# Four-layer GNN on one core: the source rows of two message passes picked on TensorE by one-hots instead of gathered from a table in DRAM

### What is the reference?

```python
def _mpnn_layer(h, efeat, src, dst, W_msg, b_msg, W_app, b_app, residual=True):
    h_src = h[src]
    m = jax.nn.relu(jnp.concatenate([h_src, efeat], axis=-1) @ W_msg + b_msg)
    agg = jax.ops.segment_sum(m, dst, num_segments=h.shape[0])
    h_new = jax.nn.relu(jnp.concatenate([h, agg], axis=-1) @ W_app + b_app)
    if residual:
        h_new = h_new + h
    return h_new
```

### What does the change do?

Early, while the slots are made, TensorE projects every edge's attributes by both message weights at once; the results (128 floats per edge) go to DRAM (`terms`), and GpSimd scatters them with 391 more indirect DMAs into `records_a`, in pair order, in a buffer that was filled with zeros. `records_d` loses its attributes (4 words per record are left). The message passes then go over the 728 tiles of pairs, in 91 groups of eight. The table of source rows stays in SBUF (`message_table`). For each group an identity product puts the edges' own terms into PSUM (one product of 512 columns); for each tile two products with one-hots of the source (made by VectorE for the lower 128 sources of the block, by ScalarE for the upper 128, from a row of source numbers that a DMA broadcasts to all partitions) add the source rows; ScalarE takes the ReLU; one product with a one-hot of the destination adds the messages to their sums. TensorE reads eight offsets from SBUF into registers ahead of the picks and eight ahead of the sums. The gathers, the turning and the projection of attributes leave these two passes. The core of the diff:

```diff
-REC = META + F
+REC = META
...
+MG = 8
+NMG = TP // MG
+MR = 4
+MQ, MREST = NMG // MR, NMG % MR
+LT = -(-TP // P)
...
+        terms = dram("terms", (P * EC, 2 * F))
+        records_a = dram("records_a", (P * TP, 2 * F))
+        low_rows = dram("low_rows", (1, TP * P), BF16)
...
+        message_table = at(9600, (NB + 1) * F).rearrange("p (b d) -> p b d", b=NB + 1)
+        picks = [at(11264 + h * MR * MG * P, MR * MG * P).rearrange("p (s c) -> p s c", s=MR) for h in range(2)]
+        places = at(19456, MR * MG * P).rearrange("p (s j c) -> p s j c", s=MR, j=MG)
+        edge_ring = at(23552, MR * MG * HID).rearrange("p (s j f) -> p s j f", s=MR, j=MG)
+        low_ring = at(27648, MR * MG * P // 2, BF16).rearrange("p (s c) -> p s c", s=MR)
+        relu_ring = at(29696, MR * MG * F).rearrange("p (s c) -> p s c", s=MR)
+        away = at(31744, 2 * MG * P // 2, BF16).rearrange("p (s c) -> p s c", s=2)
...
+            sp.wait_ge(zeros_made, 1)
+            for t in range(0, TP // 2, AFILL):
+                sp.dma_start(term_table[:, t:t + AFILL, :],
+                             zeros[:, :].bitcast(FP32).unsqueeze(1).to_broadcast([P, AFILL, 2 * HID])).then_inc(filled_a, 16)
...
+            for g in range(NTG):
+                n = min(TG, EC - g * TG)
+                sp.wait_ge(own_copied, min(2 * (g + 1), NTH))
+                sp.dma_start(own_terms[:, g * TG:g * TG + n, :], own_out[:, g % TR, 0:n, :]).then_inc(terms_stored[g % TR], 16)
+                if g + TR < NTG:
+                    load_own(g + TR)
...
-                    sp.wait_ge(table_made, g + 1)
-                    sp.dma_start(tables[n].rearrange("(p b) d -> p (b d)", p=P), t64.rearrange("p b d -> p (b d)"))\
-                        .then_inc(table_stored, 16)
-                    with sp.Fori(0, ITERS) as i:
-                        for s in range(RING):
-                            sp.wait_ge(summed, i * RING + (GPP * g + s + 1))
-                            sp.dma_start(attr_ring[:, s, :, :],
-                                         edge_table[:, bass.ds(i * (RING * GRP) + s * GRP, GRP), META:REC])\
...
+                    def load_group(i, s):
+                        q, _ = turn_of(l, s)
+                        g0 = i * MR + (NMG * l + s + 1)
+                        t0 = i * (MR * MG) + s * MG
+                        sp.wait_ge(picked_lo, g0)
+                        sp.wait_ge(picked_hi, g0)
+                        sp.dma_start(low_ring[:, q, :], low_rows[:, t0 * P:(t0 + MG) * P].to_broadcast([P, MG * P]))\
+                            .then_inc(low_in[q], 16)
+                        sp.wait_ge(msg_made, g0)
+                        sp.dma_start(edge_ring[:, q, :, :], tile_terms[:, t0:t0 + MG, :]).then_inc(edge_in[q], 16)
...
+            for s in range(TR):
+                pool.wait_ge(terms_stored[s], 16 * len(range(s, NTG, TR)))
+            pool.wait_ge(filled_a, 16 * (TP // 2 // AFILL))
+            load_terms(0)
+            load_terms(1)
+            for g in range(NTG):
+                pool.wait_ge(term_in[g % TR], 16 * (g // TR + 1))
+                for c in range(g * TG, min((g + 1) * TG, EC)):
+                    m = P if c < COLS else TAIL
+                    nc.gpsimd.indirect_dma_start(
+                        out=records_a, out_offset=bass.IndirectOffsetOnAxis(ap=slot_p[0:m, c:c + 1], axis=0),
+                        in_=term_ring[0:m, g % TR, c - g * TG, :], in_offset=None).then_inc(scattered_a[g % TR], 16)
+                if g + 2 < NTG:
+                    if g:
+                        scattered_terms(pool, g - 1)
+                    load_terms(g + 2)
...
+                for j in range(n):
+                    k = P if u * TH + j < COLS else TAIL
+                    c = (4 + u % 2) * BANK + j * P
+                    last = nc.tensor.transpose(ps[0:F, c:c + k], own_ring[0:k, g % TR, u % 2 * TH + j, :], ident[0:k, 0:k])
...
+            turn_own(0)
+            for u in range(NTH):
+                if u + 1 < NTH:
+                    turn_own(u + 1)
+                pe.wait_ge(ownT_out, u + 1)
+                if u >= 2:
+                    pe.wait_ge(own_copied, u - 1)
+                for j in range(min(TH, EC - u * TH)):
+                    k = P if u * TH + j < COLS else TAIL
+                    c = (6 + u % 2) * BANK + j * HID
+                    last = nc.tensor.matmul(ps[0:k, c:c + HID], ownT[:, u % 2, j * P:j * P + k], w_edge[:, :], start=True,
+                                            stop=True, skip_group_check=True)
...
-            def sum_group(n, i, s):
-                w = load_blocks(i, s)
-                pe.wait_ge(att_relu, i * RING + (GPP * (n - (NPASS - 2)) + s + 1))
-                pe.wait_ge(sel_ready, i * RING + (GPP * GATHERS.index(n) + s + 1))
-                sum_tiles(n, s, w, 0, GRP).then_inc(summed, 1)
...
-            def turn_attr(l, i, s, first=False):
-                n = NPASS - 2 + l
-                pe.wait_ge(att_loaded[s], i * 16 + 16 * (ITERS * l + 1))
-                if not first:
-                    pe.wait_ge(att_ready, i * RING + (GPP * l + s))
-                pe.sem_inc(pe_steps, 1)
-                for j in range(GRP):
-                    last = nc.tensor.transpose(ps[0:F, ATT0 + j * P:ATT0 + (j + 1) * P], attr_ring[:, s, j, :], ident[:, :])
-                last.then_inc(att_turned, 1)
-            def project_attr(l, i, s, first=False):
-                pe.wait_ge(att_ready, i * RING + (GPP * l + s + 1))
-                if not first:
-                    pe.wait_ge(att_added, i * RING + (GPP * l + s))
-                m0 = MSG0 + BANK * (s % 2)
-                for j in range(GRP):
-                    last = nc.tensor.matmul(ps[:, m0 + j * F:m0 + (j + 1) * F], attrT[:, j * P:(j + 1) * P],
-                                            w_msge[l][:, :], start=True, stop=True, skip_group_check=True)
-                last.then_inc(att_projected, 1)
+            def offsets(t, i, s):
+                _, v = nc.values_load_multi_w_load_instructions(
+                    t[0:1, bass.ds(i * (MR * MG) + s * MG, MG)], engines=[mybir.EngineType.PE],
+                    min_val=0, max_val=(NB - 1) * F, skip_runtime_bounds_check_because="offsets of blocks")
+                return v
+            def message_group(l, i, s):
+                q, used = turn_of(l, s)
+                g0 = i * MR + (NMG * l + s + 1)
+                c0 = MSG0 + q * BANK
+                v = offsets(from_at, i, s)
+                pe.wait_ge(relu_made, g0)
+                pe.wait_ge(edge_in[q], i * 16 + (edge_in0 + 16 * (used + 1)))
+                nc.tensor.matmul(ps[:, c0:c0 + BANK], ident[:, :], edge_ring[:, q, :, l * F:(l + 1) * F],
+                                 start=True, stop=False, skip_group_check=True)
+                pe.wait_ge(picked_lo, g0 + MR)
+                pe.wait_ge(picked_hi, g0 + MR)
+                for j in range(MG):
+                    for h in range(2):
+                        last = nc.tensor.matmul(ps[:, c0 + j * F:c0 + (j + 1) * F], picks[h][:, q, j * P:(j + 1) * P],
+                                                halves_of_table[h][:, bass.ds(v[j], F)], start=False, stop=False,
+                                                skip_group_check=True)
+                last.then_inc(msg_made, 1)
+            def message_sums(l, i, s):
+                q, used = turn_of(l, s)
+                g0 = i * MR + (NMG * l + s + 1)
+                v = offsets(to_at, i, s)
+                pe.wait_ge(places_made, g0)
+                pe.wait_ge(relu_made, g0 + MR)
+                for j in range(MG):
+                    last = nc.tensor.matmul(ps[:, bass.ds(v[j], F)], places[:, q, j, :], relu_ring[:, q, j * F:(j + 1) * F],
+                                            start=False, stop=False, skip_group_check=True)
+                last.then_inc(msg_summed, 1)
+            def message_pass(l):
+                message_group(l, 0, 0)
+                with pe.Fori(0, MQ) as i:
+                    for s in range(MR):
+                        message_group(l, i, s + 1)
+                        message_sums(l, i, s)
+                for s in range(MREST):
+                    if s + 1 < MREST:
+                        message_group(l, MQ, s + 1)
+                    message_sums(l, MQ, s)
...
+                nc.scalar.copy(ownT[:, u % 2, 0:k], ps[0:F, c:c + k]).then_inc(ownT_out, 1)
+                act.wait_ge(own_made, u + 1)
+                if u % 2 == 0 and g >= TR:
+                    act.wait_ge(terms_stored[g % TR], 16 * (g // TR))
+                c = (6 + u % 2) * BANK
+                to_ = own_out[:, g % TR, u % 2 * TH:u % 2 * TH + n, :].rearrange("p c f -> p (c f)")
+                nc.scalar.copy(to_, ps[:, c:c + n * HID]).then_inc(own_copied, 1)
...
+            def pick_upper(l, i, s):
+                q, used = turn_of(l, s)
+                g0 = i * MR + (NMG * l + s + 1)
```

(158 more changed lines are left out.)

105 lines of the change are left out of this document (55 added, 50 removed).

### Where does the old version spend its time?

How to read it: one execution, slowest core, us unless ns; L and a number is a source line. 1 busy time by engine, 2 the same in 40 slices (tenths; PEclk the granted TensorE clock), 3 DMA queues, 4 the chain that set the end, 5 groups by cost and what they waited for, 6 DMA issues and landing times.

```text
span 4852.2 us, 72971 instructions
## 1 busy us (share of the span) xinstructions
PE 3712.5 (77%) x19714; PEld 2940.2 (61%) x19715; DVE 1438.6 (30%) x4770; ACT 1110.2 (23%) x2169; POOL 2438.3 (50%) x2482
## 2 busy tenths in 40 slices
PE   5500088899999899777777557879997999889996
PEld 4500066688496599555554445654556888778885
DVE  8500088740000100444442433431233222122222
ACT  3200036500000000013452663007441111111111
POOL 0777788777000000177771756740004777557774
PEclk8555589999999899655555555558895555555555
DMA  3300025559878888312233332136562222222222
GB/s 139 72 2 2 2 84 196 171 181 295 278 243 266 317 288 284 116 40 61 70 81 84 91 83 61 26 54 224 194 226 44 52 52 52 32 53 52 52 52 30
DMA packets 439576, 570.54 MB, mean 118 GB/s; under 512 B 262443, under 2 KB 286652, under 8 KB 433820
## 3 DMA queue, kind: packets, MB, share of 16 engines
q1 hardware_dynamic: 358588, 472.40, 30.9%
q0 software_dynamic: 79712, 82.19, 9.2%
q10 hardware_dynamic: 1152, 14.48, 0.7%
HBM read 440.99 MB, written 127.84 MB: 117 GB/s over the span
## 4 chain that ended last, share of the span: by engine, by line
PE 37%; POOL 36%; issue 13%; ACT 5%; DMA 4%; DVE 4%; ACTq 1%; POOLq 0%; SPq 0%; DVEq 0%
POOL arena L663 29%; PE ps L797 11%; POOL records_p L621 8%; PE ps L873 6%; PE ps L759 6%; PE ps L821 5%; DMA arena<-adj 2%; PE ps L1013 2%; ACT arena L1187 1%; PE ps L922 1%; ACT ps L1191 1%; PE ps L1067 1%; PE ps L1040 1%; DVE arena L1354 1%; DMA arena<-table,arena 1%
## 5 line engine op out<-in xcount | busy, mean ns | idle before, releaser
L663 POOL DMA_INDIRECT arena<-table,arena x1664 | 1580.2, 950 | 1082.5 <-DMA table<-arena 532.1
L902 PE MATMUL ps<-arena 128*128 128x64 f32 x3328 | 790.2, 426 | 234.3 <-ACT arena L1234 111.5
L902 PEld LDWEIGHTS ps<-arena 128*128 128x128 f32 x3328 | 733.1, 329 | 317.9 <-issue 306.1
L759 PE MATMUL ps<-arena 128*128 128x256 f32 x1456 | 343.4, 393 | 465.7 <-DVE arena L1543 417.8
L759 PEld LDWEIGHTS ps<-arena 128*128 128x128 f32 x1456 | 279.4, 196 | 530.7 <-issue 493.1
L797 PE MATMUL ps<-arena 128*128 x5000 | 573.0, 278 | 22.2 <-DMA arena<-adj 22.1
L797 PEld LDWEIGHTS ps<-arena 128*128 128x128 f32 x5000 | 569.6, 194 | 26.5 <-DMA arena<-adj 16.0
L642 POOL DMA_INDIRECT records_d<-arena,slot_d x391 | 464.3, 1187 | 121.2 <-issue 118.0
L621 POOL DMA_INDIRECT records_p<-arena,slot_p x391 | 379.5, 971 | 233.2 <-issue 123.1
L652 POOL DMA_DIRECT2D table<-arena x10 | 5.5, 551 | 919.6 <-DVE arena L1673 832.7
L922 PE MATMUL ps<-arena 128*128 128x256 bf16 x728 | 285.3, 392 | 182.3 <-ACT ps L1191 106.3
(11 more groups left out here) (273 smaller groups left out, 3703.9 us busy)
## 6 DMA issues: line engine op xcount, KB each, us to landing
arena<-adj SPq DMA_DIRECT2D x750, 320.0 KB, 3.5
adj<-arena SPq DMA_DIRECT2D x25, 1600.0 KB
arena<-cnt_s SPq DMA_DIRECT2D x50, 800.0 KB, 4.4
arena<-cnt_d SPq DMA_DIRECT2D x50, 800.0 KB, 4.4
arena<-table,arena POOLq DMA_INDIRECT x1664
arena<-records_d SPq DMA_DIRECT2D x104, 256.0 KB, 3.1
records_d<-arena SPq DMA_DIRECT2D x16, 884.0 KB, 13.1
arena<-records_d ACTq DMA_DIRECT2D x8, 1768.0 KB, 9.8
```

The costliest lines, as they stand in the source:

```text
L663: nc.gpsimd.indirect_dma_start(out=msg_ring[:, s, j * F:(j + 1) * F], out_offset=None, in_=tables[n], in_offset=bass.IndirectOffsetOnAxis( ...
L759: last = nc.tensor.matmul(ps[:, bass.ds(cols[j], SB)], to_f[s][:, j, :], from_f[s][:, j, :], start=False, stop=False, skip_group_check=True)
L902: last = nc.tensor.matmul(ps[:, bass.ds(c, d)], sel_ring[:, s, j, :], rhs, start=False, stop=False, skip_group_check=True)
```

### How fast was the old version?

| | before |
|---|---|
| median of 3 runs | 4863.31 us (4860.18 to 4863.97) |
| profiled execution, its own time | 4854.06 us |
| span of the profile | 4852.2 us |
| mean granted TensorE clock | 0.669 of full speed |
| busy: PE / weight loads / DVE / ACT / POOL | 3712.5 / 2940.2 / 1438.6 / 1110.2 / 2438.3 us |
| DMA | 570.54 MB, 118 GB/s on average |

### Did it help?

New time over old: 1.029, so slower.

The changed kernel takes 5003.86 us (median of 4 runs, 4987.61 to 5010.52); beside it the kernel before took 4861.75 us. The ratio is 1.029, 95% interval 1.0263 to 1.0316: 142 us slower. The profiled execution spans 5000.9 us, 148.7 us more than before. The mean granted clock rose from 0.669 to 0.780.

A forecast was written before the change was run, and what follows sets the result against it. The prediction took TensorE at the low clock to bound the two message passes: 4863 us before, plus 1600 us for both passes and 30 us of delay, about 6480 us. It predicted 6400 us, range 5200 to 6650.

The forecast's parts named there:

- some 800 us more for each message pass: Message passes: with TensorE's new work each takes about 1340 us, some 800 more than before; two add 1600 us.
- the price of a 64-column instruction: Message passes: one instruction of an fp32 product with new 128x128 weights takes 0.237 us at the low clock.
- the 1036 us forecast for the picks and sums of a pass: Each message pass: 728 tiles of six instructions at 0.237 us cost TensorE 1036 us.
- the high clock: Message passes: clock rises to 2.4 GHz, 0.113 us an instruction, about 710 us a pass, end near 5250 us; chance a quarter.
- The price of two reads of offsets for each group: Message passes: each read costs half of a 1.5 us weight-load idle, 137 us a pass.
- 91 times 0.9 us forecast: Identity products of each message pass: 91 times about 1.8 us, doubled for the low clock, 165 us.
- The sum: Whole kernel: 4863 + 1600 + 30, given as about 6480 us.
- The delay ahead of `adj`: Ahead of the dense passes: most own terms hide in TensorE's and ScalarE's idle 250 to 500 us; 30 us of delay.
- The extra scatters: GpSimd: 391 more scatters take about 585 us beside the dense passes, pushing records_d close to its first reader.

### Why was the prediction wrong?

The direction was right: slower. The size was not: 6400 us with a range from 5200 us was forecast, 5004 us came. The direction held by a narrow margin and hardly for the reason given: some 800 us more for each message pass were forecast and 34 us came, and 69 us lie ahead of `adj`.

The main cause of the measured outcome: the message passes went from one limit to another nearly as long. Before, the gathers paced them at 532 us a pass; now TensorE does, with 728 padded tiles and three fp32 products each, at the full clock in 567 us. That is some 34 us more for each pass, 68 us in all. That TensorE sets the length is shown: with the identity products (one of 512 columns for each group of eight tiles) replaced by eight of them at the start of a pass (the edges' own terms left out of the messages), a pass fell to 495 us and the kernel from 5004 to 4869 us. Nearly all the rest, 69 us, is the stage of own terms, kept back by the fill of zeros ahead of it on the same queue; with the fill issued between the own terms the kernel took 4945 us and `adj` started at 635 us instead of 698 us. The last 12 us come by the end of the dense passes and were not tested; TensorE waited 28.8 us there for blocks of `adj`, before 22.2 us, while GpSimd now scattered beside them to 1797 us, before to 1207 us.

Point by point:

- The step that failed is the price of a 64-column instruction: "such an instruction takes 790.2/3328 = 0.237 us at the low clock", carried over to the new passes. It measured 0.115 us, because the clock stood at 1.00, so the 1036 us forecast for the picks and sums of a pass came as 512 us. The 0.237 us came from stages in which the clock stood at 0.50; it was a property of those stages, not of the product. With a wait of 0.9 us put into each group of the new passes the clock fell to about 0.8 and the kernel took 5485 us. What kept the clock low in the old passes is not shown in full: with twenty zero products at the start of each it rose, and fell within 15 us, before the first wait for gathered rows, while TensorE turned and projected attributes. The price at the low clock itself was nearly right: in one run a pass without identity products happened to stay at 0.50 and lasted 932 us (1036 us forecast for the same products), its twin at 1.00 489 us.
- The forecast gave the high clock a quarter as "denser identity products and the absent gather waits". The runs showed a part for each: with eight identity products at the start of a pass the clock rose to 1.00, and without waits it stayed there for the rest of the pass. TensorE's gapless work was plain in the diff (the picks of the next group stand ahead of the sums of this one), and should have weighed more than the clock of stages that wait.
- The price of two reads of offsets for each group, 137 us a pass, was wrong altogether: TensorE shows no idle time between the products of a group, so the reads cost nothing that is to be seen. This is why the case of a high clock, too, was forecast too long: 710 us a pass against 567 us, nearly all of it these 137 us.
- The identity products were right at the high clock: 91 times 0.9 us forecast; a group takes 6.22 us with its identity product and 5.36 us without, 0.86 us less.
- The sum was added up wrongly by a little: 4863 + 1600 + 30 is 6493 us, not 6480 us.
- The delay ahead of `adj` was forecast at 30 us because TensorE and ScalarE were idle there; it was 69 us. Idle engines did not help while the queue first moved 47.7 MB of zeros and the first attributes landed at 369 us.
- The extra scatters behaved as forecast (578 us against 585 us) and stayed beside the dense passes.

The Trainium skill, "TensorE: Matmul & The Clock Gate", Part 1, says that the clock starts low and that activity releases it. The traces agree for dense products: twenty zero products of 512 columns at the start of an old message pass lifted the clock (0.73 over the 15 us that begin with them). They differ for 64-column fp32 products with new weights each: without the identity products, one pass of them was busy for 925 of 925 us at 0.50. The same page of the Trainium skill, Part 4, says that transposes do not engage the full clock. The stage of own terms, a third of it transposes, fits that (busy 237 of 249 us at 0.50), but no run here separates transposes from its short waits.

### What carries over to other kernels?

A TensorE price read at the low clock in a stage that waits is not the price in a stage that does not: work out both, and look in the new order of instructions for waits between products before choosing. When gathers are replaced by one-hot products, count padded tiles times products at the full clock first; here 728 tiles of six instructions at 0.113 us and 91 identity products of 0.9 us, 576 us against 532 us with gathers, said already that there was nothing to win in these passes. Where early work is put into idle engines, check what stands ahead of its first load on its queue, and what it stands ahead of.

### What did the runs show of the hardware?

In the message passes traced without gaps the clock kept the level that it had after the first microseconds. The same gapless stretch of 64-column fp32 products ran a whole pass at 0.50 (932 us) and the next at 1.00 (489 us) in one execution, after equal starts; with eight fp32 products of 512 columns at the start, some 8 us, both passes ran at 1.00, and the times of ten runs lay within 23 us of each other. With a wait of about 0.9 us in each group (some 7 us at the full clock) it was lost again and again (0.82 and 0.79 on average). Sixteen register loads for each group of 25 products on TensorE cost no time that the trace shows.
